# K and three z tiles transposed by VectorE and DMA instead of TensorE

## What was changed

The transposes of K of all four tiles and of z of tiles 0 to 2 leave TensorE. DVE transposes 32 by 32 blocks (`dve.transpose`) into a region, SP stores the region to DRAM and loads it back with the groups of 32 partitions exchanged. The narrow products of K^T V run a group or more later, before the seventh product of a group. ACT scales z from SBUF in the odd chunks 3, 5 and 7, not in 2, 4 and 6, and POOL makes the products with u of tiles 0 to 2. The last tile of z keeps its TensorE transposes.

```diff
+            def turn_store(n, region, stored):
+                sp.dma_start(turn_dram[n].rearrange("g p x -> p g x"), region).then_inc(stored, 16)
+
+            def turn_load(n, region, loaded):
+                for g_ in range(P // DH):
+                    own = slice(g_ * DH, (g_ + 1) * DH)
+                    sp.dma_start(region[own, :, :], turn_dram[n][g_].rearrange("(g p) x -> p g x", p=DH)).then_inc(loaded, 16)
...
                     if p == 1 and c >= 1:
                         load_wd_second(c - 1)
                         load_wd(c)
+                    if p == 1 and c % 2 == 1 and c >= 3:
+
+                        sp.wait_ge(z_turn_stored, 16 * (c // 2))
+                        turn_load(NT + c // 2 - 1, half_of(rb, 0), z_turn_loaded)
...
+            def y_products(s):
+                pool.wait_ge(u_loaded, 16 * (s + 1))
+                for m in range(NK):
+                    pool.wait_ge(zg_done, NK * s + m + 1)
+                    pool.tensor_tensor(half_of(ra, 1)[:, m, :], half_of(ra, 1)[:, m, :], half_of(rb, 1)[:, m, :], ALU.mult)\
+                        .then_inc(y_done, 1)
...
             for c in range(NCP):
                 if c % 2 == 1:
                     power(NT + c // 2)
+                if c % 2 == 1 and c >= 3:
+                    y_products(c // 2 - 1)
                 if c < NCP - 1:
                     h_sums(NCP + c)
             for k in range(NK):
...
             def zgs(s):
                 if s >= 1:
                     act.wait_ge(y_done, NK * s)
+                if s < NT - 1:
+                    act.wait_ge(z_turn_loaded, 16 * (P // DH) * (s + 1))
...
                     snapshot(up(p, c))
-                    if p == 1 and c % 2 == 0:
+                    if p == 1 and c % 2 == 1 and c >= 3:
                         zgs(c // 2 - 1)
                     if p == 1 and c == NCP - 1:
                         y_his(0)
...
                 c22(gamma, home[:, BLOCK_22, :])
+                k_turn(2 * p + j, range(0, 1))
                 c21(gamma, home[:, BLOCK_21, :])
+                k_turn(2 * p + j, range(1, 2))
                 c12(gamma, home[:, BLOCK_12, :])
+                k_turn(2 * p + j, range(2, NK))
+
+            def k_turn(t, which):
+                dve.wait_ge(k_done, 8 * (t // 2 + 1))
...
+                for m in which:
+                    dve.transpose(knat_home(t)[:, :, m * P:(m + 1) * P].rearrange("p g (b n) -> p g b n", b=NB),
+                                  half_of(rb, t % 2)[:, m, :].rearrange("p (b g n) -> p g b n", b=NB, n=DH)).then_inc(k_turned, 1)
...
                 run_group(group(p, U0))
-                transpose_k(2 * p)
                 run_group(group(p, U0 + 1))
-                accumulate_kv(2 * p)
-                transpose_k(2 * p + 1)
                 run_group(gate(p, 0))
-                accumulate_kv(2 * p + 1)
-                run_group(up(p, 0))
+                run_group(up(p, 0), at_sixth=lambda: accumulate_kv(2 * p))
                 for c in range(1, NCP):
                     C = NCP * p + c
-                    run_group(gate(p, c))
+                    run_group(gate(p, c), at_sixth=(lambda: accumulate_kv(2 * p + 1)) if c == 1 else None)
```

More of the change, by code:

```diff
@@ L60, in build @@
         q_dram = scratch("q_dram", (NT, P, NK, TILE))
+        turn_dram = scratch("turn_dram", (2 * NT, P // DH, P, TILE))
         u_dram = scratch("u_dram", (NT, P, NK, TILE))
@@ L177, in build @@
         k_done = sem("k_done")
-        knat_ready = sem("knat_ready")
-        knat_done = sem("knat_done")
+        k_turned = sem("k_turned")
+        k_turn_stored = sem("k_turn_stored")
+        k_turn_loaded = [sem(f"k_turn_loaded{t}") for t in range(NT)]
         kv_ready = sem("kv_ready")
@@ L191, in build @@
         zt_ready = sem("zt_ready")
+        z_turned = sem("z_turned")
+        z_turn_stored = sem("z_turn_stored")
+        z_turn_loaded = sem("z_turn_loaded")
         zg_done = sem("zg_done")
@@ L364, in up @@
             return gate(p, c) + 1
-        def nat_bank(t, b):
-            return 4 + (b + t % 2) % 4
         def kv_bank(t):
@@ L509, in store_u, with turn_store_k, turn_load_k @@
                       .then_inc(u_stored[g_], 16)
+            def turn_store(n, region, stored):
[4 more added lines that the diff above has]
+                    sp.dma_start(region[own, :, :], turn_dram[n][g_].rearrange("(g p) x -> p g x", p=DH)).then_inc(loaded, 16)
+            def turn_store_k(t):
+                sp.wait_ge(k_turned, NK * (t + 1))
+                turn_store(t, knat_home(t), k_turn_stored)
+            def turn_load_k(t):
+                sp.wait_ge(k_turn_stored, 16 * (t + 1))
+                turn_load(t, knat_home(t), k_turn_loaded[t])
             def store_rows(i):
@@ L557, in _ @@
                 store_u(p, 0)
+                turn_store_k(2 * p)
                 next_weights(up(p, 0))
+                turn_load_k(2 * p)
                 store_u(p, 1)
+                turn_store_k(2 * p + 1)
                 if p == 0:
                     next_weights(gate(0, 1))
+                    turn_load_k(1)
                 for c in range(NCP):
@@ L588, in _ @@
                         next_weights(gate(1, c + 1))
+                        if c == 0:
+                            turn_load_k(NT - 1)
                     if p == 1 and c >= 1:
@@ L600, in _ @@
                             sp.dma_start(half_of(ra, j), xT[:, :, (2 + j) * TILE:(3 + j) * TILE]).then_inc(xt_ready[j], 16)
-                    if p == 1 and c == 0:
+                    if p == 1 and c % 2 == 0 and 2 <= c <= 6:
+                        sp.wait_ge(o_ready, NB * (c // 2))
+                        sp.dma_start(half_of(ra, 0), q_dram[c // 2]).then_inc(q_loaded, 16)
+                    if p == 1 and c == 1:
                         sp.wait_ge(kv_added, 1 + NT)
[L604 to L612, removed]
-                    if p == 1 and c == 4:
[L614 to L622, removed]
+                        sp.dma_start(half_of(ra, 1), u_dram[0]).then_inc(u_loaded, 16)
+                    if p == 1 and c in (4, 6):
+                        sp.wait_ge(y_stored, 16 * (c // 2 - 1))
+                        sp.dma_start(half_of(ra, 1), u_dram[c // 2 - 1]).then_inc(u_loaded, 16)
+                    if p == 1 and c == 4:
                         sp.dma_start(raw_down[:, :, :], y_dram[0][:, 0:2, :]).then_inc(y_loaded[0], 16)
@@ L627, in _ @@
                         load_ops(up(p, c + 1))
-                    if p == 1 and c % 2 == 0 and 2 <= c <= 6:
-                        sp.wait_ge(y_done, NK * s)
-                        sp.dma_start(y_dram[s - 1], half_of(ra, 1)).then_inc(y_stored, 16)
+                    if p == 1 and c == 0:
+                        sp.wait_ge(kv_added, NT)
+                        for j in range(2):
+                            sp.wait_ge(q_stored[j], 32)
+                            sp.wait_ge(u_stored[j], 64)
+                        sp.dma_start(half_of(ra, 0), q_dram[0]).then_inc(q_loaded, 16)
+                    if p == 1 and c % 2 == 0 and 2 <= c <= 6:
+                        sp.wait_ge(z_turned, NB * (c // 2))
+                        turn_store(NT + c // 2 - 1, raw[:, :, :], z_turn_stored)
+                    if p == 1 and c == 6:
+                        sp.wait_ge(z_turn_stored, 16 * (NT - 1))
+                        sp.dma_start(raw[:, :, :], w_o).then_inc(wo_loaded, 16)
+                    if p == 1 and c % 2 == 1 and c >= 3:
+                        sp.wait_ge(y_done, NK * (c // 2))
+                        sp.dma_start(y_dram[c // 2 - 1], half_of(ra, 1)).then_inc(y_stored, 16)
+            sp.wait_ge(y_stored, 16 * (NT - 1))
+            sp.dma_start(half_of(ra, 1), u_dram[NT - 1]).then_inc(u_loaded, 16)
             sp.wait_ge(h_done, 3 * 2 * NCP)
@@ L649, in _ @@
                 store_out(0, m, out_done_pool, m + 1)
-            sp.wait_ge(zt_ready, NK * NT)
+            sp.wait_ge(zt_ready, NK)
             sp.dma_start(gate_of(1), g_dram[1]).then_inc(g_loaded[1], 16)
@@ L1032, in u_silus @@
                 in_place(BLOCK_12, c12_done)
[L1034 to L1042, removed]
             def gate_silus(gamma):
@@ L1080, in zgs @@
                     act.wait_ge(y_done, NK * s)
+                if s < NT - 1:
+                    act.wait_ge(z_turn_loaded, 16 * (P // DH) * (s + 1))
                 for m in range(NK):
-                    act.wait_ge(zt_ready, NK * s + m + 1)
-                    act.activation(half_of(rb, 1)[:, m, :], bank[4 + m][:, :], ACT.Identity,
+                    if s < NT - 1:
+                        source = half_of(rb, 0)[:, :, m * P:(m + 1) * P].rearrange("p g (b n) -> p g b n", b=NB)
+                        out = half_of(rb, 1)[:, m, :].rearrange("p (b g n) -> p g b n", b=NB, n=DH)
+                    else:
+                        act.wait_ge(zt_ready, m + 1)
+                        source, out = bank[4 + m][:, :], half_of(rb, 1)[:, m, :]
```

(46 more changed lines are left out.)

## The program it belongs to

```python
xn = layernorm(x)
k  = elu(heads(xn @ Wqk + bqk)); q = k
v  = heads(silu(xn @ Wv + bv));  u = silu(xn @ Wu + bu)
kv = einsum('bhnd,bhne->bhde', k, v)
z  = layernorm(einsum('bhnd,bhde->bhne', q, kv)) * ln_g + ln_b
s  = (u * z) @ Wo + bo
g  = silu((silu(xn @ w_gate.T) * (xn @ w_up.T)) @ w_down.T)
out = x + s * g
```

## The kernel as it stood

| what | before |
|---|---|
| median of 3 runs | 691.43 us (690.96 to 694.25) |
| profiled execution, its span | 692.08 us, 690.3 us |
| busy PE, DVE, ACT, POOL | 99%, 71%, 40%, 48% |
| granted TensorE clock | 1.00 throughout |
| DMA moved | 163.25 MB |
| one matmul of 512 columns to the next, inside a group | 0.23 us |
| one scaling of z by ACT, L1083 | 777 ns, x16 |
| one product with u by DVE, L1525 | 857 ns, x16 |
| one 128x512 product or sum by POOL, several lines | 1.29 to 1.78 us |
| load of 1024 KB of u, from issue to landing | 7.9 us (median of 4) |
| load of seven_dram of 896 KB, from issue to landing | 6.1 us (median of 7) |
| idle of DVE on the narrow K^T V products | 5.3 us |
| waits of PE put down to "issue" at L1771 | 1.8 us |

### Its profile

How to read it: one execution, slowest core, us unless ns; L and a number is a source line. 1 busy time by engine, 2 the same in 40 slices (tenths; PEclk the granted TensorE clock), 3 DMA queues, 4 the chain that set the end, 5 groups by cost and what they waited for, 6 DMA issues and landing times.

```text
span 690.3 us, 10369 instructions
## 1 busy us (share of the span) xinstructions
PE 680.4 (99%) x3624; PEld 563.6 (82%) x3624; DVE 489.8 (71%) x751; ACT 277.6 (40%) x477; POOL 333.5 (48%) x310
## 2 busy tenths in 40 slices
PE   8999999999999999999999999999999999999997
PEld 7778788888887788888888878888888888888886
DVE  6795365667579568778554366878797788969884
ACT  4578744345243434345455422225042313341340
POOL 4568679696778959782000004224050404134542
PEclk9999999999999999999999999999999999999999
DMA  6159987997848667460688865649595965724683
GB/s 233 57 208 349 355 290 259 310 397 268 306 134 295 233 227 270 176 221 33 214 305 290 295 231 161 232 149 359 155 318 174 373 213 177 259 78 147 250 315 143
DMA packets 99027, 163.25 MB, mean 236 GB/s; under 512 B 9888, under 2 KB 47008, under 8 KB 96160
## 3 DMA queue, kind: packets, MB, share of 16 engines
q1 hardware_dynamic: 98976, 162.58, 67.7%
HBM read 94.12 MB, written 68.43 MB: 235 GB/s over the span
## 4 chain that ended last, share of the span: by engine, by line
PE 89%; DVE 8%; issue 2%; DMA 1%; ACT 1%; SPq 0%; POOL 0%; DVEq 0%; ACTq 0%; POOLq 0%
PE bank L1637 28%; PE bank L1639 28%; PE bank L1638 28%; PE bank L1841 2%; PE bank L1850 1%; PE bank L1771 1%; PE bank L1760 1%; DMA raw<-in_w_v 1%; DVE stats L1176 1%; DVE f L1508 1%; DVE hb L1351 1%; DVE hb L1410 1%; DVE xt_lo L1276 1%; DVE ra L1228 0%; DVE xt_lo L1531 0%
## 5 line engine op out<-in xcount | busy, mean ns | idle before, releaser
L1637 PE MATMUL bank<-xt_hi,wop_hi 128*128 128x512 f32 x352 | 138.0, 392 | 1.3 <-DVE u L1334 1.1
L1639 PE MATMUL bank<-xt_hi,wop_lo 128*128 128x512 f32 x352 | 137.0, 389 | 0.0
L1638 PE MATMUL bank<-xt_lo,wop_hi 128*128 128x512 f32 x352 | 137.0, 389 | 0.0
L1637 PE MATMUL bank<-xb_hi,wop_hi 128*128 128x512 f32 x272 | 106.6, 392 | 0.0
L1639 PE MATMUL bank<-xb_hi,wop_lo 128*128 128x512 f32 x272 | 105.9, 389 | 0.0
L1638 PE MATMUL bank<-xb_lo,wop_hi 128*128 128x512 f32 x272 | 105.9, 389 | 0.0
L741 POOL TENSOR_TENSOR hb<-hb 128x512 f32<-128x512 f32 x7 | 11.3, 1615 | 179.5 <-DVE hb L1433 179.5
L1063 ACT ACTIVATE h_hi<-hb 128x512 fp32r<-128x512 f32 x57 | 34.3, 631 | 126.1 <-DVE hb L1410 125.2
L1637 PEld LDWEIGHTS bank<-xt_hi,wop_hi 128*128 128x128 f32 x352 | 66.1, 188 | 16.3 <-DVE u L1334 2.3
L1637 PE MATMUL bank<-h_hi,wd 128*128 128x512 f32 x200 | 78.2, 391 | 0.1
L1638 PE MATMUL bank<-h_lo,wd 128*128 128x512 f32 x200 | 77.8, 389 | 0.0
(11 more groups left out here) (158 smaller groups left out, 1265.6 us busy)
## 6 DMA issues: line engine op xcount, KB each, us to landing
ops_dram<-wop_hi SPq DMA_DIRECT2D x60, 256.0 KB, 4.5
ops_dram<-wop_lo SPq DMA_DIRECT2D x60, 256.0 KB, 4.5
wop_hi<-ops_dram SPq DMA_DIRECT2D x60, 256.0 KB, 3.4
wop_lo<-ops_dram SPq DMA_DIRECT2D x60, 256.0 KB, 4.4
raw<-in_w_in SPq DMA_DIRECT2D x20, 512.0 KB, 4.1
wd<-seven_dram SPq DMA_DIRECT2D x7, 896.0 KB, 6.1
raw_down<-in_w_down SPq DMA_DIRECT2D x8, 512.0 KB, 5.5
q_dram<-rb SPq DMA_DIRECT2D x4, 1024.0 KB, 6.6
```

The costliest lines, as they stand in the source:

```text
L1637: pe.matmul(out, w[0], a[0], start=first, stop=False, skip_group_check=onto)
L1638: pe.matmul(out, w[0], a[1], start=False, stop=False, skip_group_check=onto)
L1639: return pe.matmul(out, w[1], a[0], start=False, stop=last, skip_group_check=onto)
```

## On the chip

The kernel now needs 8.9% more time.

The kernel became slower: 753.67 us median (752.31 to 754.80, 4 runs) against 691.94 us (690.96 to 694.25), a ratio of 1.0886 with a 95% interval from 1.0852 to 1.0920. The prediction was 690.4 us.

The account below looks back on a forecast made before the run. TensorE, busy 99% of the span at full clock, was taken as the bound. 691.4 - 13 (won) + 0.5 (later K^T V sum) + 4.5 (chunks 3 and 5) + 7 (chunk 7) = 690.4 us, between 684.5 and 697.

Parts of the forecast that it names:

- What leaves TensorE: Seven sets of 16 transposes leave PE, 1.76 us each, 12.3 us; with 0.7 us for a gap, 13 us won.
- a stop of TensorE at the narrow products that need not return: Gap of PE at the narrow K^T V products, taken as gone after the change: 0.7 us won.
- I charge nothing for K: DVE's transposes of K fit beside the groups, at no cost; only 0.5 us for the later sum of K^T V.
- z in chunks 3 and 5: Load of z behind the down operands delays ACT's rounding of h; PE waits 1.3 to 3 us each, 4.5 us together.
- Products on POOL: POOL's products, 5 to 6 us, precede its sums of h and, in chunk 7, Wo's low halves: PE waits about 7 us there.

## Looking back

### Why the prediction was wrong

It forecast 690.4 us, at most 697 us; the kernel takes 753.7 us.

**The main cause** is the round trip of seven turned tiles through DRAM, 14.67 MB more, in stretches where the DMA engines have no room or where an engine stands in line behind the landing. With z's part of the change alone the kernel took 729.7 us, and 704.8 us when the tiles were turned by VectorE but neither stored nor loaded: 25 us. With K's part alone it took 715.5 us, and 699.3 us without store and load: 16 us, or 15.4 us when each is taken over its own runs of before. That is some 40 us of the 61.7. Without any round trip z's part still cost 11.0 us and K's 6.4 us, although the transposes had left TensorE.

**What leaves TensorE: right, but for the narrow products.** I took 1.76 us for each set of 16 transposes, 12.3 us for seven; the starts of the same matmuls in both traces show 1.7 to 1.8 us a set. I also took 0.7 us as won, for a stop of TensorE at the narrow products that need not return. It did return, and longer: 2.3 and 1.6 us in the new places, where there were 0.7 and 1.1 us before.

**"I charge nothing for K": this is the step that failed first.** I looked at DVE, whose 16 transposes of K do fit: they take 0.69 us each and no wait of PE is put down to them. I did not ask about the queue and the DMA engines, though the trace before has the engines at a share of 1.02 from 374 to 389 us. K's part alone cost 21.8 us. Storing each turned tile twice, with no load and no wait for a landing, took 713.4 us, so the bytes are enough; putting the stores of u ahead of the round trip took 714.3 us, so that order does not save it, though it shortened the hole of pass 1 from 12.5 to 4.6 us and moved the one of pass 0 to the next group. The rest of K's cost is there without any transfer of K: with the tiles turned but neither stored nor loaded the kernel took 699.3 us, 6.4 us over before, although four sets of transposes had left. PE reached the first gate group earlier, had to wait 5.4 us for the store of u from a full DMA, and lost clock after it. So what leaves TensorE is won only where TensorE is what the stretch waits for.

**z in chunks 3 and 5: right mechanism, wrong size.** I saw that the load stands behind the down operands and ahead of the rounding of h in ACT's program, and allowed 1.3 to 3 us a chunk. Measured were waits of 7.0 and 8.5 us, and 9.3 and 10.7 us with the slow clock behind them. In chunk 3 ScalarE could go on 11.4 us after the load's first issue, where I took 6 to 8 us from whole-tile loads. It goes out in four parts of 32 partitions, and while they run the DMA share is 1.06 to 1.09 with 218 to 243 GB/s, where the trace before moves 387 GB/s. The Trainium skill (SBUF — State Buffer, section "Door 1: The DMA port swizzle") says that a transfer into partitions 0 to 31 reaches 8 of 16 ports, with an asymptote of about 218 GB/s. An estimate from that page's figures (218 of 436 GB/s) is that each of the four parts goes at half rate. The windows agree, with 218 GB/s; other loads ran beside them, and no run here measures such a load by itself.

**Products on POOL: half seen.** I saw them ahead of Wo's low halves and gave a wait of 7 us; it was 9.1 us, and chunk 7 cost 11.1 us with the slow clock. With z's tiles turned but neither stored nor loaded it still cost 8.4 us, so the products do most of this by themselves. In chunks 3 and 5 they cost 2.7 us each without the round trip, and not because they stood ahead of POOL's sums of h, as I had it: VectorE's operations on two SBUF inputs took 1.77 us instead of 0.69 while POOL multiplied. The trace before had shown such a price, beside another operation of POOL:

```profile
280.87 1.77 DVE L1410 TENSOR_TENSOR hb<-hb,g 128x512 f32<-128x512 f32 x1
...
279.11 2.99 POOL L712 TENSOR_TENSOR wd<-raw_down,wd 128x512 fp32r<-128x512 f32 x2
```

The Trainium skill (SBUF — State Buffer, section "Who interferes with whom") says that a DVE instruction with two SBUF inputs contends with a GpSimd instruction that reads SBUF, and one with at most one SBUF input, outside the 2-port modes, does not. The trace agrees: the sums from PSUM beside the same products stay at 0.68 us.

**Two terms were missing.** The matmuls on the down operands came late by 7.8 and 2.4 us: z's store and the loads of u and of y now stand in front of these operands in the queue. With z's part alone the first of these waits was 3.6 us, and 1.0 us without z's round trip, so most of it is z's own transfers. And after each of the six holes of 5 us and more PE works at a granted clock of 0.50, at 1.2 GHz, which cost another 2.0 to 2.4 us each time, about 13 us together. Such a hole costs more than its length.

### What to carry to other kernels

Taking work from the engine that is busy 99% of the span pays only in the stretches where the other resources have room, so look at the DMA share of those stretches first, and at what the freed engine will run into. A round trip through DRAM is not only its latency: its bytes pass the DMA engines twice, and the transfers behind it come later. Before work is put ahead of other work in an engine's own order, compare its latest arrival, not its likely one, with the slack of all that stands behind it.

### What the runs showed of the hardware

- A hole of 5 us or more in TensorE's work was followed by some 4 us at a granted clock of 0.50, where the granted clock was 1.00 ahead of the hole and again afterwards; each cost 2.0 to 2.4 us on top.
- Stretches with loads of 256 KB into 32 partitions moved 218 to 243 GB/s with the DMA engines full (a share of 1.06 to 1.09), where the answering stretch of the kernel before, without the load of z, moved 387 GB/s with a share of 1.01. Other transfers ran in both.
- The issue of one 256 KB load by the SP queue took 0.32 to 0.43 us with room, and 1.2 to 2.4 us while the DMA engines were at a share of 1.01 to 1.03, in the kernel with two stores.
- VectorE's 128x512 float32 operations on two SBUF inputs took up to 1.77 us beside POOL's products, and 0.69 us with POOL idle. With one input in PSUM they took 0.68 us beside the same products. Its transposes of 32 by 32 blocks took 0.69 us for 128x512.
- The narrow products stopped for 1.3 to 2.3 us near their end in the new place, and for 0.7 to 1.3 us in the old one, over all the kernels run. The profile puts it down to "issue", and its cause was not tried.
